# Attention: the weighing in two or three runs a step, half-width score chunks gathered in one turn

**Profiler page.** How to read it: one execution, slowest core, us unless ns; L and a number is a source line. 1 busy time by engine, 2 the same in 40 slices (tenths; PEclk the granted TensorE clock), 3 DMA queues, 4 the chain that set the end, 5 groups by cost and what they waited for, 6 DMA issues and landing times. The chain is left out here.

```text
span 901.1 us, 21091 instructions
## 1 busy us (share of the span) xinstructions
PE 794.4 (88%) x6218; PEld 543.6 (60%) x6219; DVE 447.4 (50%) x1237; ACT 459.5 (51%) x829; POOL 524.3 (58%) x691
## 2 busy tenths in 40 slices
PE   4969999999999999998300999999999999999995
PEld 2646666666666666666200566666666666666664
DVE  4534555585558566854350344444444444444442
ACT  2335666666665666655400554555455555555541
POOL 7001655557777777677684255654565565556553
PEclk9987999999999999999555999999999999999998
DMA  4011333333333333233511597999799899999993
GB/s 125 18 30 59 108 100 101 100 95 93 108 103 98 92 96 106 78 92 73 180 47 24 112 147 137 136 145 141 136 132 143 143 143 146 145 139 155 132 145 58
DMA packets 220989, 98.24 MB, mean 109 GB/s; under 512 B 172753, under 2 KB 211922, under 8 KB 220402
## 3 DMA queue, kind: packets, MB, share of 16 engines
q1 hardware_dynamic: 205154, 79.22, 42.4%
q0 software_dynamic: 15760, 18.05, 13.9%
HBM read 36.57 MB, written 18.03 MB: 61 GB/s over the span
## 5 line engine op out<-in xcount | busy, mean ns | idle before, releaser
L858 PE MATMUL banks<-W,lo 128*128 x852 | 198.0, 383 | 5.2 <-issue 4.3
L872 PE MATMUL banks<-W,SX 128*128 x1704 | 198.0, 273 | 1.3 <-DVE lo L1385 1.3
L872 PEld LDWEIGHTS banks<-W,SX 128*128 128x128 f16 x1704 | 166.1, 98 | 36.8 <-issue 3.4
L1378 DVE SCALAR_TENSOR_TENSOR area<-SX,area 128x512 f16<-128x512 f32 x142 | 98.5, 694 | 166.6 <-ACT area L1073 166.0
L1121 DVE TENSOR_REDUCE mx<-banks 128x2 f32<-128x308 f32 x256 | 116.0, 471 | 120.6 <-PE banks L662 120.0
L492 POOL TENSOR_TENSOR gate<-gate 128x1 f32<-128x1 f32 x174 | 83.4, 479 | 142.8 <-DMA out_dram<-lo,ids 37.7
L858 PEld LDWEIGHTS banks<-W,lo 128*128 128x128 f16 x852 | 83.8, 98 | 93.7 <-issue 11.6
L698 PE MATMUL banks<-SX,W 128*34 128x128 f32 x1536 | 130.0, 280 | 8.3 <-DVE attn L1143 4.6
L1069 ACT ACTIVATE SX<-banks 128x512 f32<-128x512 f32 x142 | 84.9, 598 | 72.3 <-PE banks L858 70.6
L698 PEld LDWEIGHTS banks<-SX,W 128*34 128x34 f32 x1536 | 87.3, 112 | 41.6 <-issue 24.1
L956 ACT ACTIVATE SX<-banks 128x512 f32<-128x512 f32 x160 | 91.6, 594 | 27.5 <-PE banks L686 25.9
(11 more groups left out here) (139 smaller groups left out, 991.3 us busy)
## 6 DMA issues: line engine op xcount, KB each, us to landing
area<-area SPq DMA_DIRECT2D x192, 32.0 KB
hi<-experts_dram SPq DMA_DIRECT2D x24, 256.0 KB, 3.2
lo<-experts_dram SPq DMA_DIRECT2D x24, 256.0 KB, 3.7
xt<-x_dram SPq DMA_DIRECT2D x16, 256.0 KB, 2.9
xr<-x_dram SPq DMA_DIRECT2D x32, 128.0 KB, 2.7
out_dram<-x SPq DMA_DIRECT2D x32, 128.0 KB, 2.4
n_dram<-n SPq DMA_DIRECT2D x32, 128.0 KB, 2.2
SX<-experts_dram SPq DMA_DIRECT2D x3, 1024.0 KB, 7.8
```

The lines of the kernel that those rows point to most:

```text
L858: last = mm(UP[par][u], xgT[:, par, xa, c, :], W16[:, bass.ds(v + (at + wa * PIECE), PIECE)], start=c == 0 and n == 0, stop=c == DC - 1 an ...
L872: last = mm(Y[:, 0:D], hT[slot][:, k // 4, ha, k % 4], W16[:, bass.ds(v + (at + wa * PIECE), D)], start=k == 0 and n == 0, stop=k == F // ...
L1378: V.scalar_tensor_tensor(hN[slot][:, u, 1], hh[:, par, u * 512:(u + 1) * 512], H_SCALE, hN[slot][:, u, 0], ALU.mult, ALU.subtract).then_in ...
```

**Timings so far.**

| what | value |
|---|---|
| median time | 910.86 us |
| the profiled execution | 902.86 us, span 901.1 us |
| TensorE matmul busy | 794.4 us (88%) |
| VectorE, ScalarE, GpSimd busy | 447.4, 459.5, 524.3 us |
| turn of the maxima, first and last start | 65.0 and 417.4 us |
| weighing matmuls (line 698), 128x34 float32 | 130.0 us busy, 1536 records |
| shifted scores (line 686) | 84.0 us busy, 768 records |
| scores (line 662) | 72.6 us busy, 256 records |
| exponential of one turn on ScalarE (line 956) | 594 ns each, 160 of them |
| taking the turned tokens on ScalarE (line 922) | 597 ns each |

**Computes.**

```python
def ref(x, ctx):                       # x (4, 1024, 256), ctx (4, 154, 256)
    q, k, v = heads(layernorm(x) @ Wq.T + bq), heads(ctx @ Wk.T + bk), heads(ctx @ Wv.T + bv)
    attn = softmax(q @ k.T / sqrt(16)) # 16 heads
    x = x + (attn @ v) @ Wo.T + bo
    n = layernorm(x)
    w, idx = top_k(softmax(n @ router_w + router_b), 2)
    return x + sum(w[e] * gelu(n @ up[e].T) @ down[e].T for e in idx)
```

**Modification.** The two half-width chunks of each quad, which came last among its five chunks, now make up the fifth turn by themselves. In the step two weighings follow each other, some scores move, the fifth turn of shifted scores stands right behind a weighing, and the turn of the new tokens goes to the end. The turn of the maxima has 64 columns of weights instead of 32 (the added ones are zero). ScalarE's order is changed to match.

```diff
-        mh = sb("mh", [P, 2 * H], F16)
+        mh = sb("mh", [P, SIDE], F16)
...
         def chunk(i):
 
-            quad, c = divmod(i, 5)
-            if c == 4:
-                return [(quad, s, 2, KEY_REST, HALF_KEYS, s * HALF_KEYS) for s in range(2)]
+            if i >= 4 * QUADS:
+                return [(i - 4 * QUADS, s, 2, KEY_REST, HALF_KEYS, s * HALF_KEYS) for s in range(2)]
+            quad, c = divmod(i, 4)
             return [(quad, c % 2, c // 2, (KEY_FIRST, KEY_SECOND)[c // 2], P, 0)]
...
-                mm(MT[0:2 * H, 0:P], mh[:], ident16[:], start=True, stop=True).then_inc(m_full, 1)
+                mm(MT[0:SIDE, 0:P], mh[:], ident16[:], start=True, stop=True).then_inc(m_full, 1)
...
                 scores(n, 3)
                 weigh(k, 0)
+                weigh(k, 1)
                 scores(n, 4)
-                weigh(k, 1)
                 turn_attn(m)
                 if par == 0 and (p, "count") in PJ_USE:
                     count_experts((p - 2) // BATCH_PAIRS - 1)
                 scores(n, 5)
                 shifted_scores(k, 3)
+                scores(n, 6)
                 project_out(m)
-                scores(n, 6)
+                scores(n, 7)
                 weigh(k, 2)
                 shifted_scores(k, 4)
-                scores(n, 7)
                 if late:
                     turn_n2(p - 2)
-                if coming:
-                    turn_x(p + 2)
                 weigh(k, 3)
                 turn_max(n)
                 weigh(k, 4)
                 if late:
                     logits(p - 2)
+                if coming:
+                    turn_x(p + 2)
...
                 expo(k, 3)
                 for i in pieces[1:]:
                     first_piece(i)
+                expo(k, 4)
                 if par == 0 and pair_there(p - 2):
                     take_n2T(p - 2)
-                expo(k, 4)
+                place_max(n)
                 if par == 1 and pair_there(p + 2):
                     take_xnT(p + 2)
-                place_max(n)
...
             V.memset(cnt[:], 0.0)
+            V.memset(mh[:, 2 * H:SIDE], 0.0)
```

**Predicted.** TensorE was taken to bound the attention stage: some 2.0 us a step saved, 0.7 us given back, net 1.3 us over 32 tiles is 42 us, taken as 40 us off 910.86 us. Forecast 871 us, range 856 to 890 us.

**Outcome.** The kernel now needs 2.7% less time.

The changed kernel takes 885.89 us (median of 4 runs, 883.46 to 897.28) against 909.7 us before, measured beside it (4 runs, 906.97 to 911.97): a ratio of 0.973, with a 95% interval of 0.968 to 0.978. The two profiled executions are 883.46 and 902.86 us.

What follows compares the result with a forecast made beforehand.

Steps and rivals of the forecast that it cites:

- The price of entries into half width, exits from it and odd fifth matmuls: TensorE's attention step: two pairs less 0.43 us, with fewer entries and exits 0.6 us, gathering 1.0 us; some 2.0 us.
- the gathered scores: Shifted scores: a turn with one half-width chunk takes 0.50 us, four slots 0.21 us; gathering four such chunks saves about 1.0 us.
- matmuls of the two halves run side by side in pairs: Weighing: alternating halves run side by side at 0.21 us a pair, an odd fifth matmul paying for a whole pair.
- The waits of an ordinary step: TensorE waiting for the exponential, the normalised attention and ScalarE's turned tokens: 0.7 us a step given back.
- net 1.3 us over 32 tiles: Attention steps: net saving of 1.3 us over 32 tiles is 42 us, taken as 40 us since early steps give less.
- The rival of a slower kernel: Attention steps: half-width records not dear by mode, reordered waits of 0.7 us over 32 steps stay alone: 933 us; slower 0.04.

**Why the prediction was right, and where it was off.**

**The forecast was 871 us, 856 to 890 us, faster with 0.93; measured were 885.89 us.** Direction and range hold. Of the 40 us forecast, 24 us came (19.4 us between the two profiled executions). The measured time lies 4 us below the upper end of a range that made no room for the routings; that it held is in part luck.

**Main cause.** TensorE pays for each change of output width between matmuls, about 0.24 us for leaving full width and coming back, and the change takes a step from eight such round trips to two or three. With the half-width scores made full width in the kernel before (so that other scores stand in their place) and nothing else touched, a turn of shifted scores (five matmuls) takes 0.29 us instead of 0.45. Gathering the half-width scores alone took two ordinary steps (without routing) from 22.44 to 20.87 us, reordering and padding alone to 21.20, both together to 20.34. The Trainium skill, "TensorEngine Tiling (Array Packing)", section Tiling Modes, says that changing the tiling mode, as opposed to the tile within a mode, drains the engine. The trace agrees: entering half width costs 0.11 us in front of a weighing, leaving it 0.10 us, where the forecast had 0.13 (a weighing of four lasts 0.56 us in front of a full-width matmul and 0.46 in front of a half-width one), and the round trip 0.24 us around half-width scores (0.45 against the 0.21 us of four slots). That the weighing is float32 and the scores float16 is not the price: in the kernel before a score is followed by a full-width float32 matmul after 0.14 us (313.56 to 313.70), by a weighing after 0.24.

**The price of entries into half width, exits from it and odd fifth matmuls was nearly right.** Forecast were 2.0 us a step less TensorE work. Measured from start to start: the weighings with the turn of the maxima went from 3.8 to 2.9 us, the shifted scores from 2.1 to 1.2 us, entries save 0.1 us, in sum 1.8 us. The term that was too large is the gathered scores, 1.0 us. It took 0.50 us for the price of a turn with a half-width chunk, read from the turn in front of the projection; the others take 0.45. With the chunks gathered and the old order that turn still took 0.50 us, as the projection starts 0.05 us after ScalarE's copy of the turned attention ends, in both kernels.

**That matmuls of the two halves run side by side in pairs was right in its price (0.21 us a pair), too strict in its rule of alternation.** With four matmuls of one half and then four of the other the last weighing took 1.44 us instead of 1.02; with two and two nothing changed. An odd fifth paid for a whole pair: 0.77 us against 0.56. The same section of the Trainium skill says that different tiles can load and multiply in parallel; the trace agrees, over short runs of one half.

**The waits of an ordinary step were sized right.** Forecast were 0.7 us a step given back, for the exponential, the normalised attention and ScalarE's turned tokens. The three stand in the trace with 0.32, 0.42 and 0.46 us, and a fourth that was not named, the wait for a maximum before the seventh scores, with 0.48 us: 1.68 us in two steps against 0.49 before, 0.6 us a step. That counts from the end of the record before; from start to start they lengthen two steps by 2.3 us against 0.6 before, 0.8 us a step. The net of an ordinary step is 1.05 us, where 1.3 us was forecast.

**The step that failed was "net 1.3 us over 32 tiles".** It held every step to be ordinary. There are three batches in which VectorE routes, that is chooses the experts of its tokens, over two steps each, and these pairs of steps went from 23.59, 24.20 and 24.21 us to 25.67, 25.43 and 26.23, while an ordinary pair fell from 22.44 to 20.34. VectorE is busy 21.47 us of the first 25.67 and TensorE 19.43, so there the bound had passed from TensorE to VectorE and little was to be had. In the second batch VectorE takes 21.7 us from the first maximum of the pair to the end of the second split of the maxima (257.67 to 279.33), in the kernel before 21.5 us (270.85 to 292.36).

In the second and third batch that growth is the doing of the new order. The gathered chunks alone, in the old order, left them at 23.95 and 23.95 us, and the new order and padding alone took them to 25.55 and 25.88 us, with VectorE no busier. The second batch, gathered alone and then reordered and padded alone:

```profile
271.34:295.29 23.95, 20.32 (x218) 14.57 (x216) 20.54 (x71) 14.67 (x30) 17.67 (x27) 1.00 0.38 113
271.73:297.28 25.55, 21.51 (x220) 15.47 (x216) 20.44 (x70) 14.81 (x29) 17.15 (x24) 1.00 0.31 91
```

The traces show where: the last score of the step waits for a maximum behind the routing, and in the new order a weighing and the fifth turn of shifted scores stand behind that score, too. From it to the turn of the maxima there are 2.73 us with the new order alone (294.55 to 297.28) and 1.30 us with the gathered chunks alone (293.99 to 295.29). The first batch took 26 us in both, with other causes mixed in (in one of them the granted clock was 0.93). Moving six routing operations behind the maxima of their step brought the pairs of the changed kernel to 24.2 to 24.8 us and no lower.

Over the 27 steps from the fifth turn of the maxima on, 13.5 pairs at 1.3 us a step would have given 35.1 us, at the measured 2.10 us a pair 28.4 us, and 15.7 us came. Of the missing 12.7 us, 11.6 are the three routings: against an ordinary pair of their kernel they took 5.33, 5.09 and 5.89 us more, before 1.15, 1.76 and 1.77. Granted clocks of 0.57 over 4 us in the second and third routing, behind waits of 1.65 to 2.07 us, are part of that; with the routing operations moved the clock stayed at 1.00. The remaining 1.1 us is a balance of waits for packed queries that come late and shorter last steps. Why the packed queries come late (up to 2.21 us) was not isolated.

**The rival of a slower kernel, that half width costs nothing and the new waits stay alone,** is refuted: with the half-width scores made full width in the kernel before, it took 893.34 us against 902.47.

**What to carry to other kernels.**

Put matmuls of one output width next to each other, and pad the odd one out to the width of its neighbours: here each round trip between widths cost 0.21 to 0.24 us, about as much as a turn of four full matmuls. Balance the two halves of the output rows within a run, since an odd matmul pays for a whole pair. When the bounding engine gets 1.8 us shorter in a step of 11.2 us, look for the steps in which another engine has extra work, sum those by that engine's busy time, and see what the new order puts behind its last result: here the new order alone made the second and third routing 1.4 and 1.7 us longer.

**What the runs showed that was not expected.**

- A matmul with 32 output columns between ones with 34 is a change of width like any other, and one with 64 is not: 0.25 us for one 32-column turn between weighings.
- Runs of two matmuls on one half overlap with the other half as well as strict alternation (1.03 against 1.00 us for two turns), runs of four do not (1.44 against 1.02 us).
- Ahead of the 3.00 us wait in the first routing, two operations of VectorE are long beside GpSimd. The timelines of VectorE and of GpSimd in the changed kernel:

```profile
174.27 1.23 DVE L1247 TENSOR_TENSOR rt<-rt,rs 128x64 f32<-128x64 f32 x1
177.01 1.13 DVE L1130 TENSOR_SCALAR mh<-mx 128x16 f16<-128x16 f32 x1
```

```profile
174.26 1.16 POOL L533 TENSOR_TENSOR W<-hi,W 128x512 f16<-128x512 f32 x1
176.96 1.15 POOL L533 TENSOR_TENSOR W<-lo,W 128x512 f16<-128x512 f32 x1
```

Elsewhere in the same routing these two operations of VectorE take 0.22 and 0.17 us, together 2.0 us more. Here each begins with a subtraction of GpSimd and ends 0.1 us or less after it. The Trainium skill, "SBUF — State Buffer", section SBUF: two separate sides, says that these two engines arbitrate for a shared port pair, which one instruction holds for its whole length while the other blocks. The lengths in the trace agree with that; no run here separates the cause. It does not explain why the later routings grew: the second and third batch have five such long operations each, and the kernel before has the same five.
